# Moving one expert's add to GpSimd and one variance forward in the last stage of a mixture-of-experts kernel

### What is the reference?

```python
# x: the block's input with its residual; y1: the first layer norm's output
h = jnp.einsum('ecd,edf->ecf', disp, w1) + b1[:, None, :]
y = (jnp.einsum('ecf,efd->ecd', h, w2) + b2[:, None, :]).reshape(E * cap, D)
out = jnp.where(keep[:, None], gate_val[:, None] * y[jnp.minimum(slot, E * cap - 1)], 0.0)
...
y2 = _ln(y1 + _moe(y1, wg, w1, b1, w2, b2), ln2_g, ln2_b)
...
x = x + _L0_ffn_ref(...)
```

### What does the change do?

In VectorE's round 2 the variance of expert 2 is computed ahead of expert 1's product with g2 instead of behind it. VectorE no longer adds the kept rows of expert 4 (the fifth, `E // 2`); GpSimd does so, with the same operands and semaphores, behind the stores of expert 3 and ahead of those of expert 4.

```diff
@@ -372,6 +372,12 @@
             for e in range(E):
                 if e == 0:
                     pool.wait_ge(s_bst, 16 * NJ)
+                if e == E // 2:
+                    zs = zo[:, e * 2 * D:(e + 1) * 2 * D].rearrange("p (s d) -> p s d", s=2)
+                    pool.wait_ge(s_xe[e], 16)
+                    pool.wait_ge(s_zg, e + 1)
+                    pool.wait_ge(s_zo, e)
+                    pool.tensor_tensor(zs, zs, slots[:, e, :, D:2 * D], ALU.add).then_inc(s_zo, 1)
                 for s in range(2):
                     c = (e * 2 + s) * D
                     pool.wait_ge(s_zo, halves(e, s) if e >= E - 2 else e + 1)
@@ -806,10 +812,13 @@
                     inverse_deviation(e - 1)
                 expert_sum(e)
                 sum_stats(e)
+                if e == 2:
+                    sum_variance(e)
                 if e >= 2:
                     gained(e - 1)
-                sum_variance(e)
-                if e >= 2:
+                if e != 2:
+                    sum_variance(e)
+                if e >= 2 and e - 1 != E // 2:
                     expert_out(e - 1)
                 if e == 0:
                     b12_add(E - 1)
```

### Where does the old version spend its time?

The page is one execution under the profiler, slowest core; times in us unless marked ns, Lnnn a source line. Parts: engine busy times, 40 slices in busy tenths (PEclk is TensorE's granted clock), DMA queues, the critical chain, the costliest instruction groups (busy, mean ns, idle before and its releaser), DMA issues.

```text
span 212.1 us, 3292 instructions
## 1 busy us (share of the span) xinstructions
PE 191.9 (90%) x1021; PEld 146.4 (69%) x1022; DVE 153.0 (72%) x504; ACT 67.6 (32%) x179; POOL 111.0 (52%) x153
## 2 busy tenths in 40 slices
PE   6998999999999999999999999989999979999500
PEld 2777787777867867767787786676887767777300
DVE  0537456898798798999879879988838304699970
ACT  2121311332432351252242325213231162566440
POOL 2254414222657566378366556658463660467673
PEclk9969999999999999999999999999999999999965
DMA  6899999971802934002283176391365189702211
GB/s 186 263 399 443 272 399 410 370 291 34 349 15 102 306 141 149 3 0 99 43 315 127 64 226 219 126 321 76 124 219 233 49 254 371 271 27 99 77 40 51
DMA packets 12154, 40.10 MB, mean 189 GB/s; under 512 B 1902, under 2 KB 5250, under 8 KB 10825
## 3 DMA queue, kind: packets, MB, share of 16 engines
q1 hardware_dynamic: 9520, 34.41, 45.9%
q0 software_dynamic: 2096, 5.05, 6.6%
q10 hardware_dynamic: 520, 0.44, 0.7%
HBM read 28.62 MB, written 12.62 MB: 194 GB/s over the span
## 4 chain that ended last, share of the span: by engine, by line
issue 28%; POOL 25%; PE 18%; DVE 12%; DMA 11%; ACT 2%; SPq 1%; POOLq 1%; DVEq 0%
DMA slot_rows<-disp,slot 4%; PE psW L924 4%; POOL zw L289 4%; POOL hb L269 3%; POOL x_sb L293 3%; DMA x_sb<-in_x_tok 3%; POOL slot_rows L308 3%; POOL disp L263 3%; POOL rstd_b L259 2%; POOL rstd_y L259 2%; DMA arena<-in_x_fm 2%; PE psTB L838 2%; DMA arena<-slot_rows 2%; PE psKV L894 2%; POOL nmb L284 1%
## 5 line engine op out<-in xcount | busy, mean ns | idle before, releaser
L924 PE MATMUL psW<-ring 128*128 128x256 f32 x256 | 60.2, 381 | 0.0
L924 PEld LDWEIGHTS psW<-ring 128*128 128x128 f32 x256 | 47.6, 190 | 6.8 <-issue 0.9
L308 POOL DMA_INDIRECT slot_rows<-disp,slot x16 | 16.2, 1015 | 12.5 <-issue 5.1
L378 POOL DMA_INDIRECT out_x<-disp,arena x16 | 16.5, 1030 | 6.9 <-issue 5.7
L263 POOL TENSOR_TENSOR disp<-xres,rows 128x512 f32<-128x512 f32 x8 | 10.3, 1284 | 16.3 <-DVE o_sb L591 16.3
L838 PE MATMUL psTB<-arena,wc 128*128 128x256 f32 x64 | 15.6, 387 | 1.6 <-DVE xres L553 1.6
L901 PE MATMUL psP<-wo_sb,oT 128*128 128x264 f32 x64 | 15.9, 392 | 0.0
L894 PE MATMUL psKV<-win_sb,hd 128*128 128x512 f32 x32 | 15.1, 593 | 0.0
L901 PEld LDWEIGHTS psP<-wo_sb,oT 128*128 128x128 f32 x64 | 11.7, 190 | 3.1 <-issue 1.1
L838 PEld LDWEIGHTS psTB<-arena,wc 128*128 128x128 f32 x64 | 11.5, 190 | 3.3 <-issue 2.1
L398 ACT ACTIVATE x1T<-psTB 128x512 f32<-128x512 f32 x8 | 4.8, 597 | 27.1 <-PE psTB L838 27.1
(11 more groups left out here) (172 smaller groups left out, 418.3 us busy)
## 6 DMA issues: line engine op xcount, KB each, us to landing
ring<-in_w12in SPq DMA_DIRECT2D x8, 2048.0 KB, 9.3
slot_rows<-disp SPq DMA_DIRECT2D x8, 514.0 KB, 8.9
arena<-slot_rows SPq DMA_DIRECT2D x7, 514.0 KB, 6.9
out_x<-x_sb SPq DMA_DIRECT2D x8, 256.0 KB, 3.7
arena<-in_x_fm SPq DMA_DIRECT2D x1, 1024.0 KB, 8.4
x_sb<-in_x_tok SPq DMA_DIRECT2D x1, 1024.0 KB, 10.5
win_sb<-in_win SPq DMA_DIRECT2D x1, 640.0 KB, 6.8
rows<-in_rows SPq DMA_DIRECT2D x1, 640.0 KB, 7.9
```

The source lines that it names most:

```text
L308: pool.indirect_dma_start(out=xdisp, out_offset=bass.IndirectOffsetOnAxis(ap=slot[:, l, j:j + 1], axis=0), in_=disp[:, l * NJ + j, :], in_ ...
L378: pool.indirect_dma_start(out=out_rows, out_offset=bass.IndirectOffsetOnAxis(ap=slots_i[:, e, s, TOK:TOK + 1], axis=0), in_=zo[:, c:c + D] ...
L924: mm = pe.matmul(AC[:, c * D:(c + 1) * D], ring[:, e % 2, 0, t, c * P:(c + 1) * P], ring[:, e % 2, 1, t, :], start=(t == 0), stop=(t == 7))
```

### How long did it take before?

| what | value |
|---|---|
| time, median of 3 runs | 213.13 us (212.62 to 214.47) |
| the profiled execution, its own time | 213.85 us |
| the profiled execution, its span | 212.1 us |
| mean granted TensorE clock | 0.972 |
| PE busy | 191.9 us (90%) |
| DVE busy | 153.0 us (72%) |
| ACT busy | 67.6 us (32%) |
| POOL busy | 111.0 us (52%) |

### What did the forecast say?

The prediction took GpSimd's issue of output stores, with little slack beside VectorE's rounds, to bound the last 28 us. It summed 213.13 + 1.0 - 0.1 = 214.0 us, range 213.2 to 214.9 us.

### Did it help?

Slower: a run takes 0.65% more time than it did.

The changed kernel took 214.91 us (median of 20 runs, 213.75 to 218.08), the kernel before 213.79 us in its 20 runs (212.28 to 216.29). The ratio is 1.0065, 95% interval 1.0042 to 1.0088: 0.65% slower, about 1.4 us. Ratios here are taken from fast executions (slow ones, three of the 20 after the change and one before, are left out), so they need not agree with the two medians, which lie 1.12 us apart.

The account below looks back on a forecast made before the run.

Parts of the forecast that it names:

- the right queue: GpSimd's indirect stores in the last 28 us: issued without a break from 201.54 us to the last store at 208.06 us.
- its starting time: Time of the kernel before, from which the prediction summed its terms: 213.13 us.
- The fifth expert's first store goes 1.39 us late.: GpSimd, ahead of that store: 1.18 us of add plus 0.89 us of wait replace a 0.68 us gap.
- The way to a faster kernel: Store 0.30 us behind GpSimd's add, shorter VectorE round pulling later stores forward: 212.9 us; no chance of its own given.
- The slack of the sixth expert gives 0.38 us back.: GpSimd idles 0.68 us ahead of its first store, usually 0.30; the 0.38 us leaves net about 1.0 us.
- VectorE's stall behind GpSimd's add adds nothing, since VectorE still ends ahead of the last store.: Small product at 198.01 us held; VectorE ends about 207.5 us, GpSimd's last store near 209.1: adds nothing.
- The swap costs nothing, as no work is added.: VectorE, variance of the third expert exchanged with product of the second: drops no work, zero.
- VectorE's shorter round takes 0.1 us off.: Removed 0.66 us add mostly covered the round trip to ScalarE: 0.1 to 0.2 us gained, 0.1 subtracted.

### Why was the prediction wrong?

The kernel became 0.65% slower (interval 0.42 to 0.88%), about 1.4 us. The main cause is GpSimd's add of the fifth expert's kept rows: put into the queue that issues the output stores, it made the last store 1.19 us late when it was moved alone, out of 1.34 us for the whole change (last stores are counted from the start of GpSimd's product for the first expert). Part of it comes through VectorE, whose `-mean * rstd` for the sixth expert stood still until GpSimd's add was done. The swap of the variance gives the rest, about 0.18 us. The prediction had a slowdown of 0.9 us and 214.0 us, at most 214.9; 214.91 us was measured. It named the right queue and the right stall. What failed are two steps that it put at nothing, the stall (0.34 us) and the swap (0.18 us), and its starting time, which was 0.66 us low. Step by step:

- *The fifth expert's first store goes 1.39 us late.* Right: 1.33 us with the add alone (1.20 us of add and 0.80 us until the store, in a gap that had been 0.68 us). The way to a faster kernel, a store 0.30 us behind the add, did not come; nor does its 212.9 us follow from the prediction's own terms, as 1.18 + 0.30 - 0.68 - 0.38 - 0.1 is still 0.32 us of loss, some 213.5 us.
- *The slack of the sixth expert gives 0.38 us back.* Right where VectorE is not stalled: with one operand of `-mean * rstd` taken from PSUM, the memory of the matrix products, instead of SBUF, which removes the stall, the fifth's first store came 1.36 us later than with the swap alone and the sixth's first 0.95 us, so 0.41 us came back. With the stall, when the add was moved alone, 1.19 of 1.33 us were still there at the sixth's first store, so only 0.14 us came back. The idle time was used up, 0.68 to 0.30 us, but the fifth's second store took 1.36 us instead of 1.15 and its first 0.99 instead of 0.97, which ate 0.23 us.
- *VectorE's stall behind GpSimd's add adds nothing, since VectorE still ends ahead of the last store.* Wrong, though the stall came as foreseen: 1.09 us instead of 0.15, up to the end of GpSimd's add, and VectorE ended ahead of the last store. With the stall alone taken away (the product reads one operand from PSUM and takes 0.16 us), the last store started 0.34 us earlier. The stall had shifted VectorE's products and adds over the starts of stores, and the stores took 0.38 us longer in sum. And VectorE stalled by as much without GpSimd's add made the last store 0.79 us later than with the swap alone, against 0.81 us for the add without the stall: the sixth expert's first store then waits for VectorE. So that VectorE ends ahead of the last store did not show that its stall is free. Each hides more than half of the other, so undoing one alone would have won back 0.34 or 0.36 us of 1.34.
- *The swap costs nothing, as no work is added.* Wrong: 0.18 us. With the variance behind the product, the statistics and the product each had another instruction between themselves and the user of their result; swapped, variance follows statistics after 0.79 us where the product had followed after 0.72, and the add follows the product's start after 0.70 us where it had been 0.77 us with the variance in between; the variance's own 0.16 us now come on top. Done in all five rounds that have both it made each 3.29 us instead of 3.11 and the last store 0.90 us late. That waiting for the preceding result is the reason is read from these start times and was not tested by itself. The 0.18 us reach the last store because, ahead of the new add, VectorE and not GpSimd sets the pace: in the kernel before, the fifth's first store began 0.79 us after VectorE's add had ended (197.64 to 198.43 us), as it did where GpSimd is seen to wait for VectorE (the run in which a sum of 800 elements held VectorE and GpSimd had no add, 201.14 to 201.93 us). The 0.68 us of idle time ahead of that store were therefore a wait for VectorE, though the timeline calls them "issue".
- *VectorE's shorter round takes 0.1 us off.* Wrong to subtract: the round did get 0.13 us shorter from product to reciprocal (1.21 instead of 1.34 us), since VectorE then idled 0.36 us for ScalarE's square root. But the stall behind it held VectorE 0.94 us longer, and from the new add on GpSimd issued without a break, so nothing could leave sooner.

The corrected sum: the add without the stall makes the fifth's first store 1.36 us late, the slack gives 0.41 us back, and another 0.14 us come back at the seventh's first store, which no longer waits 0.05 us for VectorE and takes 0.97 instead of 1.06 us. That leaves 0.81 us. With 0.34 us for the stall and 0.19 us for the swap (the mean of its two traces) it is 1.34 us, as in the trace of the whole change, and 1.4 us by the ratio. In absolute time most of the miss is another one: 214.91 us is 0.91 us above the forecast, and 0.66 us of that is the starting time, a median of 213.13 us of three runs where 20 runs of the kernel before have 213.79 us. From there the prediction's 0.9 us would have given 214.7 us, with the same two steps wrong.

The stall itself follows a rule that the Trainium skill states: in "SBUF — State Buffer", section "Who interferes with whom", a VectorE instruction with two SBUF inputs contends with a GpSimd instruction that reads SBUF, and one with at most one SBUF input, outside the 2-port performance modes, does not. This case's traces agree: 1.09 us with both operands in SBUF, 0.16 us with one of them in PSUM, both started inside GpSimd's add.

### What carries over to other kernels?

Before work is moved to an engine that also issues stores, read the idle time ahead of each store from the timeline: here there were 0.38 us per expert to spare, and a 2.0 us add and wait could not fit. Find out also what that idle time waits for: here it was the other engine, so that engine's delays reached the last store as well. What the move frees on the other engine is only what did not cover a wait: the 0.66 us add had covered a trip to ScalarE, and taking it away freed 0.13 us. Where one change lengthens two engines that feed the same store, give each its own experiment, and compare stretches of the trace that begin at the same instruction when the whole time varies by more than the change.

### What did the runs show that I had not expected?

How long GpSimd is busy with an indirect store goes with what VectorE is doing when it begins. In the tails of all eight traces (the kernel before, the changed one and six experiments, 16 stores each) a store that begins with no product or add of VectorE on two SBUF tensors running, or with at most 0.13 us of one left, takes 0.97 to 0.99 us (the first store of the tail, which is left out in what follows, 1.06 us in each). With 0.18 to 0.22 us of one left it takes 1.02 to 1.06 us, with 0.29 to 0.31 us left 1.14 to 1.16 us, with 0.35 us left 1.20 us, with 0.49 to 0.53 us left 1.34 to 1.38 us. Instructions of VectorE with one input do not lengthen these later stores so: one that began with 0.55 us of the statistics left, or with 0.82 us of the sum of 800 elements, took 0.97 or 0.98 us. When the VectorE stall was removed, the same stores followed this at their new places: the fifth expert's second store fell from 1.36 to 0.97 us, and its first, which now began 0.25 us before the end of a product, rose from 0.99 to 1.12 us. What in the store is held up, no run shows.
